# Four graph layers on one chip: two pairs of graphs joined in the projections and the scores, sums left in PSUM

**Profile.** How to read it: one execution, slowest core, us unless ns; L and a number is a source line. 1 busy time by engine, 2 the same in 40 slices (tenths; PEclk the granted TensorE clock), 3 DMA queues, 4 the chain that set the end, 5 groups by cost and what they waited for, 6 DMA issues and landing times.

```text
span 235.9 us, 5634 instructions; the slowest of 8 cores (233.1 to 235.9 us)
## 1 busy us (share of the span) xinstructions
PE 212.8 (90%) x2176; PEld 193.0 (82%) x2176; DVE 188.3 (80%) x443; ACT 162.2 (69%) x526; POOL 77.5 (33%) x82
## 2 busy tenths in 40 slices
PE   5699999899999789499997988999999999999951
PEld 5698888688889679389895976888889998999950
DVE  0538979994899899686999999799769656858885
ACT  2654999999998465638898997897726564163530
POOL 1032544066231753852375355237101000000111
PEclk9799999999999999959999997999999999999995
DMA  6899981000000000000000000000000000100111
GB/s 148 185 302 325 367 312 62 3 3 4 3 3 0 3 0 6 0 0 0 4 0 3 0 3 0 1 4 0 3 0 0 3 0 0 47 1 3 44 44 44
DMA packets 5354, 11.38 MB, mean 48 GB/s; under 512 B 720, under 2 KB 2896, under 8 KB 4944
## 3 DMA queue, kind: packets, MB, share of 16 engines
q1 hardware_dynamic: 4896, 10.24, 13.8%
q10 hardware_dynamic: 432, 0.79, 1.4%
HBM read 9.98 MB, written 1.05 MB: 47 GB/s over the span
## 4 chain that ended last, share of the span: by engine, by line
PE 49%; DVE 27%; ACT 13%; POOL 3%; issue 3%; DMA 2%; POOLq 0%; ACTq 0%; DVEq 0%
PE bank_A L327 11%; PE bank_B L327 9%; ACT E L597 7%; PE bank_B L520 5%; DVE y L829 4%; PE bank_A L520 3%; PE bank_A L375 3%; DVE nmax L786 3%; DVE xT_lo L835 3%; PE bank_B L375 3%; DMA xT<-in_xt 2%; PE bank_A L350 2%; ACT E L603 2%; DVE stats L816 2%; DVE bank_A L783 2%
## 5 line engine op out<-in xcount | busy, mean ns | idle before, releaser
L713 POOL TENSOR_TENSOR E<-E,rsum 128x512 f32<-128x512 f32 x32 | 34.5, 1088 | 39.9 <-DVE rsum L790 39.9
L597 ACT ACTIVATE E<-bank_A,nmax 128x128 f32<-128x128 f32 x64 | 23.5, 428 | 4.5 <-DVE nmax L786 4.5
L597 ACT ACTIVATE E<-bank_B,nmax 128x128 f32<-128x128 f32 x64 | 23.5, 427 | 0.4 <-DVE nmax L786 0.4
L361 PE MATMUL bank_A<-kT,qT 32*128 32x128 f32 x128 | 19.8, 293 | 1.3 <-DVE vnat L862 0.6
L724 POOL TENSOR_TENSOR rstd<-var,minus_half 128x1 f32<-128x1 f32 x8 | 4.4, 558 | 49.1 <-DVE var L944 49.1
L327 PE MATMUL bank_A<-xT_hi,w_hi 128*128 128x256 f32 x64 | 17.7, 298 | 3.1 <-DVE w_lo L749 3.1
L361 PEld LDWEIGHTS bank_A<-kT,qT 32*128 32x128 f32 x128 | 16.4, 194 | 4.8 <-issue 2.3
L721 POOL TENSOR_TENSOR rstd<-var,minus_half 128x2 f32<-128x2 f32 x12 | 8.8, 734 | 34.1 <-DVE var L825 34.1
L361 PE MATMUL bank_B<-kT,qT 32*128 32x128 f32 x128 | 19.9, 294 | 0.0
L327 PE MATMUL bank_B<-xT_hi,w_hi 128*128 128x256 f32 x64 | 18.4, 308 | 0.9 <-DVE xT_lo L835 0.8
L829 DVE SCALAR_TENSOR_TENSOR y<-y,mv,rstd 128x256 f32<-128x256 f32 x24 | 15.5, 684 | 3.4 <-POOL rstd L721 3.2
(11 more groups left out here) (201 smaller groups left out, 774.0 us busy)
## 6 DMA issues: line engine op xcount, KB each, us to landing
w_in<-in_weights SPq DMA_DIRECT2D x3, 1024.0 KB, 16.1
xT<-in_xt SPq DMA_DIRECT2D x4, 256.0 KB, 8.1
l_in<-in_l_weights SPq DMA_DIRECT2D x2, 512.0 KB, 10.6
xn<-in_x SPq DMA_DIRECT2D x4, 256.0 KB, 13.4
out<-xn SPq DMA_DIRECT2D x8, 128.0 KB, 1.7
row<-in_rows SPq DMA_DIRECT2D x1, 896.0 KB, 14.0
w_in<-in_weights ACTq DMA_DIRECT2D x3, 256.0 KB, 7.3
absent<-in_adj SPq DMA_DIRECT2D x4, 128.0 KB, 9.8
```

Of the source, the lines that this page charges most:

```text
L361: mm = nc.tensor.matmul(bank[:, at:at + P], p.qT[hs, c, ns], p.kT[hs, c, ns], start=True, stop=True)
L597: a = nc.scalar.activation(p.E[:, part].rearrange("p g c n -> p (g c) n")[:, k], p.AB[part % 2][:, k * P:(k + 1) * P], ACT.Exp, bias=p.nma ...
L713: nc.gpsimd.tensor_tensor(e, e, p.rsum[:, part].unsqueeze(2).to_broadcast([P, SB, P]), ALU.mult).then_inc(mine, 1)
```

**Starting point.**

| what | value |
|---|---|
| time, median of 3 runs | 239.62 us (237.72 to 246.27) |
| the profiled execution's own time | 237.66 us |
| its span on the slowest core | 235.9 us |
| TensorE busy (matmul) | 212.8 us, 90% |
| VectorE busy | 188.3 us, 80% |
| ScalarE busy | 162.2 us, 69% |
| GpSimd busy | 77.5 us, 33% |
| chain that ended last | TensorE 49%, VectorE 27%, ScalarE 13%, GpSimd 3%, issue 3%, DMA 2% |

**Reference program.**

```python
# layer 0: 8 heads of 32, adj the mask
q, k, v = x @ Wq.T + bq, x @ Wk.T + bk, x @ Wv.T + bv
pros = softmax(where(adj == 0, -16384, q_h @ k_h.T))
z = z_init = v_h
for _ in range(4):
    z = 0.9 * (pros @ z) + 0.1 * z_init
x = layernorm(x + z) * gamma + beta
# layer 1: one head of 256
x = layernorm(x + softmax(mask((x @ Wq) @ (x @ Wk).T / 16)) @ (x @ Wv) @ Wo + bo) * gamma + beta
# layer 2: 8 heads of 32, with biases, then Wo
x = layernorm(x + concat_h(softmax(mask(q_h @ k_h.T / sqrt(32))) @ v_h) @ Wo + bo) * gamma + beta
# layer 3: labels 1 to 4 of adj (adj holds 0 and 1), a gated unit
weight = (adj == label) / (sum(adj == label) + 1e-8)
out = relu(concat_label(weight @ x) @ Wd.T + bd)
r = sigmoid(out @ Wri.T + bri + x @ Wrh.T + brh)
z = sigmoid(out @ Wzi.T + bzi + x @ Wzh.T + bzh)
n = tanh(out @ Wni.T + bni + r * (x @ Wnh.T + bnh))
x = layernorm((1 - z) * n + z * x) * gamma + beta
```

**Patch.** Pairs 0 and 1, and pairs 2 and 3, become quads (`Quad`). Their tiles lie side by side, and the four banks of a quad are one PSUM tensor. The projections k0, q0, g1, k2, q2, nh, rh, ri and ni are done once for a quad, 512 columns wide, with one bank for each output chunk; ScalarE evicts 512 columns at a time. z is joined for the first quad (`zq`) and stays per pair for the second. Scores are computed for both pairs of a quad in one step, and the two pairs use different heads at the same time, so four row groups. `y` stays in PSUM up to the normalisation, which becomes a `tensor_scalar` from PSUM to SBUF. The orders of all four compute engines are new; the order of the loads is as before.

```diff
+Q = 2
+QUADS = PAIRS // Q
...
-        "mixt.1@1 nh@3 out@3 z@2 rh@3 ri@3 mixt@2 mixt.1@2 ni@3 z@3 mixt@3 mixt.1@3",
+        "k0 q0 v0@1 v0 s0 s0.1 l1w k0@2 s0.2 s0.3 q0@2 v0@2 v0@3 p0 s0@2 s0.1@2 p0@1 p0.1 p0.2 p0.3 hop0 hop0.1",
...
+        "agg.3 agg.2@2 agg.3@1 nh out out@1 agg.3@2 lab.2@3 agg.1@3 rh lab.3@3 agg.2@3 ri agg.3@3 ni nh@2 out@2",
+        "out@3 zq rh@2 mixt@1 ri@2 mixt mixt.1@1 ni@2 mixt.1 z@2 z@3 mixt@2 mixt.1@2 mixt@3 mixt.1@3",
...
-        class Pair:
+        class Quad:
 
 
             def __init__(self, i):
                 def own(name, shape, dt=F32):
+                    return sb(f"quad_{name}_{i}", [P, Q] + shape, dt)
+
+                self.xT, self.xT_hi, self.xT_lo = own("xT", [NC, GN]), own("xT_hi", [NC, GN], F32R), own("xT_lo", [NC, GN], F32R)
+                self.y, self.qk, self.E = own("y", [G, D]), own("qk", [2, NC, GN]), own("E", [HC, G, NC, P])
+                self.nT = over(self.y, f"quad_nT_{i}", [P, Q, NC, GN], F32)
+                self.qT, self.kT, self.rT, self.gT = (self.qk[:, :, k] for k in (0, 1, 0, 1))
+                self.E_r = over(self.E, f"quad_E_r_{i}", [P, Q, HC, NC, GN], F32R)
+                self.oT_hi, self.oT_lo = self.E_r[:, :, 0], self.E_r[:, :, 1]
+                self.banks = ctx.enter_context(nc.psum_tensor(f"banks_{i}", [P, 2, Q, 512], F32))
+                self.A, self.B = (tuple(self.banks[:, k, c] for c in range(Q)) for k in range(2))
+
+        quads = [Quad(i) for i in range(QUADS)]
+
+        class Pair:
+
+
+            def __init__(self, i):
...
+                self.xT, self.xT_hi, self.xT_lo = self.quad.xT[:, a], self.quad.xT_hi[:, a], self.quad.xT_lo[:, a]
...
+                self.qT, self.kT, self.rT, self.gT = (self.quad.qk[:, a, k] for k in (0, 1, 0, 1))
...
+                self.A, self.B = (self.quad.banks[:, k, a] for k in range(2))
+                mine = slice(a * GN, (a + 1) * GN)
+                self.ni = self.quad.banks[:, 1, :, mine]
+                self.mixed = tuple(t[:, mine] for t in (self.A, self.B))
...
+                beside = tuple(t[:, D:2 * D] for t in self.AB)
+                self.sums = {"0": beside, "1": tuple(self.A[:, g * D:(g + 1) * D] for g in range(G)), "2": beside}
...
+        def lead(it):
+
+            return it - it % Q
+
+        def gate_z(it, part):
+
+            return finished(lead(it), "scalar", "zq") if lead(it) == 0 else finished(it, "scalar", "z", part)
+
+        def members(it):
+
+            return range(lead(it), lead(it) + Q)
...
-            def project(bank, names, first=True, last=True):
+            def project(banks, names, first=True, last=True):
+
+                for oc in range(NC):
+                    w = slice(oc * P, (oc + 1) * P)
+                    terms = []
+                    for n, x_hi, x_lo in names:
+                        terms += [(t[:, SLOT[n], kc, w], x_hi[:, :, kc]) for kc in range(NC) for t in (w_hi, w_lo)]
+                        terms += [(w_hi[:, SLOT[n], kc, w], x_lo[:, :, kc]) for kc in range(NC)]
+                    for i, (a, b) in enumerate(terms):
+                        mm = nc.tensor.matmul(banks[oc], a, b, start=first and i == 0, stop=last and i == len(terms) - 1)
+                return mm
+
+            def project_pair(bank, names):
 
                 for oc in range(NC):
                     w = slice(oc * P, (oc + 1) * P)
...
-                        mm = nc.tensor.matmul(bank[:, oc * GN:(oc + 1) * GN], a, b,
-                                              start=first and i == 0 and (last or oc == 0),
-                                              stop=last and i == len(terms) - 1 and (first or oc == NC - 1))
+                        mm = nc.tensor.matmul(bank[:, oc * GN:(oc + 1) * GN], a, b, start=i == 0, stop=i == len(terms) - 1)
                 return mm
...
-            def scores(p, part):
+            def head(it, row):
+
+                return (row + HC // Q * (it % Q)) % HC
+
+            def scores(it, part):
 
                 two, g = divmod(part, G)
                 for c in range(NC):
                     at, ns = (g * NC + c) * P, slice(g * P, (g + 1) * P)
-                    for bank, h in zip(p.AB, (2 * two, 2 * two + 1)):
-                        hs = slice(h * HD, (h + 1) * HD)
-                        mm = nc.tensor.matmul(bank[:, at:at + P], p.qT[hs, c, ns], p.kT[hs, c, ns], start=True, stop=True)
+                    for i in members(it):
+                        p = pairs[i]
+                        for bank, n in zip(p.AB, (2 * two, 2 * two + 1)):
+                            h = head(i, n)
+                            hs = slice(h * HD, (h + 1) * HD)
+                            mm = nc.tensor.matmul(bank[:, at:at + P], p.qT[hs, c, ns], p.kT[hs, c, ns], start=True, stop=True)
                 return mm
...
-            def attend(bank, v, PT, g):
+            def attend(it, bank, v, PT, g):
 
                 for h in range(HEADS):
                     c, hh = divmod(h, HC)
                     mm = nc.tensor.matmul(bank[hh * HD:(hh + 1) * HD, c * P:(c + 1) * P],
-                                          v[:, g, h * HD:(h + 1) * HD], PT[:, hh, g, c],
+                                          v[:, g, h * HD:(h + 1) * HD], PT[:, head(it, hh), g, c],
                                           start=True, stop=True)
                 return mm
...
                 if step == "k0":
                     weights_ready("k0")
-                    pe.wait_ge(*finished(it, "vector", "x0"))
-                    if it == SPARE:
+                    for i in members(it):
+                        pe.wait_ge(*finished(i, "vector", "x0"))
+                    if it == lead(SPARE):
                         pe.wait_ge(*finished(0, "vector", "l1w"))
-                    project(p.A, [("k0", p.xT_hi, p.xT_lo)]).then_inc(mine, 1)
...
                 if step == "v0":
                     weights_ready("v0")
-                    pe.wait_ge(*finished(it, "scalar", "k0"))
+                    pe.wait_ge(*finished(lead(it), "scalar", "k0"))
                     natural(p.A, "v0", p.xT_hi, p.xT_lo).then_inc(mine, 1)
...
                     if part == 0:
                         pe.wait_ge(*finished(it, "scalar", "k" + step[1]))
                         pe.wait_ge(*finished(it, "scalar", "q" + step[1]))
-                        pe.wait_ge(*finished(it, "vector", "v" + step[1]))
+                        for i in members(it):
+                            pe.wait_ge(*finished(i, "vector", "v" + step[1]))
                     elif part == G:
-                        pe.wait_ge(*finished(it, "scalar", "exp" + step[1], 1))
-                    scores(p, part).then_inc(mine, 1)
+                        for i in members(it):
+                            pe.wait_ge(*finished(i, "scalar", "exp" + step[1], 1))
+                    scores(it, part).then_inc(mine, 1)
                 if step in ("p0", "p2"):
...
+                if step == "zq":
+                    weights_ready("zh")
+                    pe.wait_ge(*finished(it, "scalar", "r"))
+                    project(q.A, [("zh", q.xT_hi, q.xT_lo), ("zi", q.oT_hi, q.oT_lo)]).then_inc(mine, 1)
                 if step == "z":
                     weights_ready("zh")
-                    pe.wait_ge(*finished(it, "scalar", "r"))
-                    project(p.A, [("zh", p.xT_hi, p.xT_lo), ("zi", p.oT_hi, p.oT_lo)]).then_inc(mine, 1)
+                    pe.wait_ge(*finished(lead(it), "scalar", "r"))
+                    project_pair(p.A, [("zh", p.xT_hi, p.xT_lo), ("zi", p.oT_hi, p.oT_lo)]).then_inc(mine, 1)
...
-                    to, bank = (p.kT, p.A) if step == "k0" else (p.qT, p.B)
-                    for c in range(NC):
-                        a = nc.scalar.activation(to[:, c, :], bank[:, c * GN:(c + 1) * GN], ACT.Identity,
-                                                 bias=colc(f"b{step}", c))
+                    to, banks = (q.kT, q.A) if step == "k0" else (q.qT, q.B)
+                    for c in range(NC):
+                        a = nc.scalar.activation(to[:, :, c], halves(banks[c]), ACT.Identity, bias=colc(f"b{step}", c))
...
-                        dve.wait_ge(*finished(it, "tensor", "s" + step[4], part + G - 1))
+                        dve.wait_ge(*finished(lead(it), "tensor", "s" + step[4], part + G - 1))
...
-                    nc.vector.tensor_tensor(p.y[:, part, :], p.AB[part][:, D:2 * D], p.xn[:, part, :],
-                                            ALU.add).then_inc(mine, 1)
+                    nc.vector.tensor_tensor(p.sums[step[1]][part], p.sums[step[1]][part], p.xn[:, part, :], ALU.add).then_inc(mine, 1)
...
-                        a = nc.vector.bn_stats(p.stats[:, g, :], p.y[:, g, :])
+                        a = nc.vector.bn_stats(p.stats[:, g, :], p.sums[str(part)][g])
...
-                        a = nc.vector.scalar_tensor_tensor(p.y[:, g, :], p.y[:, g, :], p.mv[:, g, 0:1],
```

(171 more changed lines are left out.)

2 lines of the change are left out of this document (removed), and 119 rows, old and new, of the table ORDER.

**Forecast.** TensorE was taken as busy in 90% of the span, rarely waiting behind the start. Savings of 1 + 4 + 3.5 + 3 us and 4 lost took 7.5 us off 239.6: 232 us, range 225 to 240.

**Outcome.** The kernel now needs 4.2% more time.

The changed kernel took 248.01 us (median of 4 runs, 246.45 to 249.11), beside 238.67 us for the kernel before in the same session. The ratio is 1.0418, 95% interval 1.0379 to 1.0457: slower by some 10 us.

A forecast was written before the change was run, and what follows sets the result against it.

The forecast's parts named there:

- The failed step: Whole kernel: ScalarE's shorter evictions and the new orders of steps give perhaps 3 us back.
- joined steps wait for the slower pair: Joined steps of two pairs: named as a loss without a size of its own, within 4 us lost in all.
- 4 us lost: All losses: first k0 1 to 2 us later, joined steps waiting, 2 to 3 us of VectorE work at the end.
- The first softmax stretch: First softmax: exception to TensorE rarely waiting; the chain lies on ScalarE's exponentials, 24 instructions in 4.20 us.
- The way to the other side: Layer boundaries: stagger of four becomes two, TensorE waits some 10 us more, row groups do not overlap: 243 us; slower 0.12.
- The four row groups: Scores on TensorE: fall from 14 to 7 us if four row groups overlap; 4 of the 7 saved counted.
- The wide projections: Projections on TensorE: a 512-column joined step costs 2.79 us where two narrow cost 2.84, about 1 us in all.
- The normalisation: Normalisation on VectorE: about 420 ns instead of 684, 6 us of VectorE, 3 to 4 us of the end.
- Start and end: First k0 needs both pairs' inputs, 1 to 2 us later; VectorE finishes two pairs at the end, 2 to 3 us.

**Why the prediction was wrong.**

The prediction was 232 us, in 225 to 240; 248.0 came. The main cause is the new interleaving of the four pairs. Put alone on the kernel before, with every instruction as it was, the new orders took 254.0 us instead of 237.7: 16 us, more than the change as a whole loses.

**The failed step: the new orders counted as a gain, and the lost stagger at nothing.** The forecast has "ScalarE's shorter evictions and the new orders give perhaps 3 back". It names "joined steps wait for the slower pair" as a loss, but its 4 us lost are used up by the later start and the busier end. What the orders do can be read off them. Before, TensorE's order has layer 1's first step of pair 0 (`g1`) between steps of layer 0 of pairs 2 and 3 (`back0.6@2 g1 hop0.3@3`), and `g1` stands ahead of `n1@1`. A joined `g1` needs `n1@1`, so it can't stand there; in the new order it comes nine steps behind `n1@1`, behind the very last layer 0 step of all pairs (`back0.7@2 g1`). The joined step does not force it so far back; whether a nearer place is better was not tried by itself. The same holds for layer 3: before, its first large step (`lab`) stands ahead of pair 3's last scores (`s2.3@3`), after it behind those of all pairs. Layer 2's exponentials, which went pair by pair from 106.8 to 160.8 us, go two pairs at a time from 125.3 to 163.0 us with the orders alone, with no pair left in layer 1 beside them, and TensorE runs out of other pairs' matmuls. In layer 0 the pairs' exponentials lie no closer than before, and there only the finer interleaving of the steps is new. With the orders alone TensorE's time without a matmul rose from 23.1 to 34.0 us; its waits for the exponentials, their scaling and their copies rose from 0.7 to 8.9 us. The same 2,176 matmuls kept it busy for 5.2 us longer, at a granted clock of 0.92 and 0.85 in the two softmax stretches instead of 1.00 and 0.95. In the changed kernel the time without a matmul is 39.5 us. From 165 to 210 us TensorE is busy for 44.6 of 45 us before and for all 45 after, so what it did not do earlier comes at the end: at 210 us the changed kernel has 26.6 us of its work left, the one before 18.3.

**The first softmax stretch was misread.** The forecast calls it the exception in which TensorE waits, since the chain there lies on ScalarE. But from 22 to 65 us TensorE before was idle for only 1.1 us: other pairs' matmuls filled it. That filling is what the change lost there (7.9 us idle after).

**The way to the other side was right in its first half, with the wrong price.** The forecast's strongest argument against itself was that the stagger of four pairs becomes one of two and that TensorE waits. It tied this to a second failure (row groups that do not overlap), and gave 243 us and a chance of 0.12 to slower. The row groups overlap and the loss came still.

**The four row groups: mechanism right, term mis-sized.** The forecast was 4 us of the 7 that the scores lose on TensorE. With both pairs on the same two row groups the changed kernel took 258.3 us, so the groups are worth 10 us in its orders: 32 passes take 2.05 us instead of 1.17 to 1.21, which is the 7 us, and a lower clock adds to it. The Trainium skill, in "TensorE: Matmul & The Clock Gate", section "Why this matters for your kernels", has contractions on 32 rows run concurrently if each lies in a row group of its own. By that rule the two pairs' passes overlap, and the trace agrees (1.17 against 2.05 us).

**The wide projections: right.** "About 1 us": 12 joined matmuls take 2.77 us at full clock, two sets of narrow ones 2 times 1.42. Split again into narrow ones, the changed kernel took 249.0 us, at a ratio to before (1.0454) that can't be told from the change's (1.0418). ScalarE's work fell by 4.1 us with the wider evictions and the rest; what that gave the end was not isolated.

**The normalisation: size right by luck, reason wrong.** It said 420 ns for the new instruction, and 3 to 4 us at the end. With the sums in PSUM alone the kernel before took 234.4 us, 3.3 less. But the instruction takes 535 ns and the old one had a median of 480: what went are its long instances of up to 1,497 ns beside GpSimd, and with them 3.4 us of TensorE's waits for the result. The forecast read the mean of 684 ns as the usual duration.

**Start and end: right in kind, the start short in size.** The first projection (k0) starts at 9.53 us instead of 7.95, as said. But the first exponential comes at 24.54 instead of 20.88. That is not only the joined wait for both pairs' v: with the orders alone, on single pairs, it comes at 25.64. Behind the last projection, z of pair 3, the end takes 12 us instead of 9, 3 us as forecast. These were read from the traces and not isolated.

**The sum, as run:** the new orders alone cost 16 us (254.0). With the joined steps, the sums in PSUM and the scores on two row groups it is 258.3, another 4. These are runs of two sessions, at ratios to before of 1.0673 (1.0600 to 1.0746) and 1.0836 (1.0766 to 1.0906). As the sums alone gave 3.3 us back, the joined steps cost some 7 us besides the orders, if the two effects add. So the rival cause, the joined steps themselves, is at work too, at less than half the price; which of their waits make it was not isolated. Four row groups take 10 back: 248. Beyond this it is open how the orders' 16 us divide between start, softmax stretches and end, and whether the joined kernel has an order that beats 238 us; one other interleaving took 260.4.

**What to carry to other kernels.**

Joining two independent streams for wider instructions ties their progress: look first at what each busy engine does while the other stages run, and whether the step that must now wait for both stood ahead of something it will wait for. An order of steps is a change like any other and can be run alone on the old kernel, which is the first experiment to make. On a kernel whose TensorE fills other engines' stages with another stream's work, less work on TensorE does not pay for a lost stagger.

**What the runs showed of the hardware.**

- Passes in different row groups overlap even where eight in two row groups are issued ahead of eight in the other two: 32 passes in 1.27 us, against 1.17 when alternated and 2.05 in two row groups.
- A VectorE `scalar_tensor_tensor` with SBUF operands of 128x256 took up to 1,497 ns beside a GpSimd operation, with a median of 480. The `tensor_scalar` that reads PSUM took 514 to 545 ns throughout, beside the same GpSimd operation too.
- Behind 2.75 us without a matmul and 1.1 us of matmuls TensorE's granted clock fell from 1.00 to 0.50, and 512-column matmuls came 0.43 us apart instead of 0.23: an idle stretch can cost again in the work that follows it (12 of them took 4.52 us instead of 2.77). Not each does: behind 2.28 us without a matmul, in the same trace, 24 of them ran at full clock in 5.75 us.
